# Swapping the value product and the transposes of the inverse softmax sums in a gated cross-attention block

### What is the reference?

```python
# attention; q = layernorm(x), k = v = context
q = rms_norm(q, q_norm_w);  k = rms_norm(k, k_norm_w)
q = q * cos + rotate_half(q) * sin          # and the same for k
scores = where(causal, einsum('bgnqd,bgkd->bgnqk', qg, k) * scale, -1e30)
attn = softmax(scores, axis=-1)
out = einsum('bgnqk,bgkd->bgnqd', attn, v)  # "the values"
x = x + tanh(g_xattn[0]) * (out @ w_out.T)
# feed-forward
X = layernorm(x).astype(float16)
D = gelu(X @ W0.T + bias0).astype(float16)
E = (D @ W1.T + bias1).astype(float16)
x = x + tanh(g_ffn[0]) * E
```

### What was edited?

In each period from sequence 4 on, `apply_values` is issued ahead of `transpose_inv_sum` on TensorE. The periods of sequences 0 to 3 (`first_period`) keep the old order. No wait, buffer or bank is changed, and no other engine's program.

```diff
@@ period(f, unit), TensorE
                 if f + 1 < SEQS:
                     transpose_qk(f + 1)
                 unit = fill(unit, units[2])
+                apply_values(f)
                 transpose_inv_sum(f)
-                apply_values(f)
                 unit = fill(unit, units[3])
                 if f > TILES:
                     transpose_x2(f - 1)
```

### Where does the old version spend its time?

How to read it: one execution, slowest core, us unless ns; L and a number is a source line. 1 busy time by engine, 2 the same in 40 slices (tenths; PEclk the granted TensorE clock), 3 DMA queues, 4 the chain that set the end, 5 groups by cost and what they waited for, 6 DMA issues and landing times.

```text
span 428.9 us, 8868 instructions
## 1 busy us (share of the span) xinstructions
PE 392.3 (91%) x3190; PEld 280.3 (65%) x3190; DVE 294.1 (69%) x1069; ACT 202.1 (47%) x677; POOL 160.1 (37%) x186
## 2 busy tenths in 40 slices
PE   8468866999999889989999999999999999999996
PEld 3244433478776555668877667678866766788884
DVE  5877745688978777979845886799747584562112
ACT  1625666276665547633373663733385361333000
POOL 5472111161946466515213745607024621010330
PEclk9758967999999999999999999999999999999999
DMA  6993000214204120133500132133610000220001
GB/s 194 290 385 131 18 21 6 98 61 150 98 2 139 50 72 2 42 90 110 169 29 18 57 116 71 57 117 99 199 51 2 27 25 26 75 98 2 24 24 49
DMA packets 33467, 35.28 MB, mean 82 GB/s; under 512 B 3216, under 2 KB 26896, under 8 KB 33296
## 3 DMA queue, kind: packets, MB, share of 16 engines
q1 hardware_dynamic: 32704, 34.62, 25.0%
q10 hardware_dynamic: 720, 0.10, 0.1%
HBM read 30.52 MB, written 4.19 MB: 81 GB/s over the span
## 4 chain that ended last, share of the span: by engine, by line
PE 55%; DVE 15%; ACT 11%; POOL 10%; issue 7%; DMA 1%; ACTq 0%; POOLq 0%; DVEq 0%
PE ps L928 22%; PE ps L951 13%; ACT probs_even L487 7%; PE ps L898 7%; PE ps L891 6%; POOL qk_sin L364 4%; DVE probs_t L632 2%; POOL qk_roped L376 2%; POOL qk_roped L372 2%; PE ps L875 2%; PE ps L863 2%; DVE w_lo L691 2%; DVE probs_even L622 1%; DVE w_lo L676 1%; DVE x_normed L670 1%
## 5 line engine op out<-in xcount | busy, mean ns | idle before, releaser
L951 PE MATMUL ps<-w_hi,hidden 128*128 128x512 f32 x256 | 108.2, 423 | 0.4 <-issue 0.4
L928 PE MATMUL ps<-x_t,w_hi 128*128 128x512 f32 x256 | 100.5, 392 | 1.4 <-ACT x_t L493 1.4
L951 PE MATMUL ps<-w_lo,hidden 128*128 128x512 f32 x256 | 100.2, 391 | 0.0
L928 PE MATMUL ps<-x_t,w_lo 128*128 128x512 f32 x256 | 99.7, 390 | 0.0
L487 ACT ACTIVATE probs_even<-probs_even,minus_max 128x128 f32<-128x128 f32 x224 | 86.6, 389 | 18.1 <-DVE minus_max L622 18.1
L401 POOL CAST hidden<-hidden 128x512 fp32r<-128x512 f16 x64 | 44.9, 714 | 91.8 <-ACT hidden L501 56.3
L501 ACT ACTIVATE hidden<-ps,bias 128x512 f16<-128x512 f32 x64 | 44.0, 688 | 70.4 <-PE ps L928 70.4
L898 PE MATMUL ps<-w_out,mixed_t 128*128 128x512 f32 x128 | 62.6, 635 | 3.1 <-DVE mixed_t L643 3.1
L951 PEld LDWEIGHTS ps<-w_hi,hidden 128*128 128x128 f32 x256 | 48.4, 189 | 15.7 <-issue 6.0
L676 DVE TENSOR_TENSOR w_lo<-w_raw,w_hi 128x512 fp32r<-128x512 f32 x64 | 53.2, 833 | 6.1 <-ACT w_hi L516 4.4
L928 PEld LDWEIGHTS ps<-x_t,w_hi 128*128 128x128 f32 x256 | 48.0, 188 | 12.5 <-ACT x_t L493 1.7
(11 more groups left out here) (70 smaller groups left out, 458.2 us busy)
## 6 DMA issues: line engine op xcount, KB each, us to landing
w_raw<-in_w_t SPq DMA_DIRECT2D x40, 512.0 KB, 4.0
x_ring<-in_x SPq DMA_DIRECT2D x16, 256.0 KB, 2.8
out<-x_ring SPq DMA_DIRECT2D x16, 256.0 KB, 2.0
ctx_ring<-in_ctx SPq DMA_DIRECT2D x16, 64.0 KB, 2.5
w_out<-in_w_out_t SPq DMA_DIRECT2D x1, 1024.0 KB, 10.7
keys_ring<-in_ctx SPq DMA_DIRECT2D x16, 64.0 KB, 2.0
keys_ring<-in_ctx SPq DMA_DIRECT2D x16, 48.0 KB, 1.8
keys_ring<-in_ctx SPq DMA_DIRECT2D x16, 32.0 KB, 2.2
```

What stands on the lines that cost most here:

```text
L928: last = nc.tensor.matmul(ps[:, FFN + f % 2, :], half[:, f % W0_RING, k, :], x_t[:, k, :], start=(k == 0 and half is w0_hi), stop=(k == KC ...
L951: last = nc.tensor.matmul(ps[:, FFN + t % 2, :], hidden[:, c % HIDDEN_RING, f % CHUNK, :], half[:, f * D:(f + 1) * D], start=(f == 0 and h ...
```

### What were the times without the change?

| what | before |
|---|---|
| median of 3 executions | 434.08 us (431.23 to 435.27) |
| the profiled execution | 430.71 us |
| its span in the profile | 428.9 us |
| TensorE matmul busy (PE) | 392.3 us, 91% |
| VectorE busy (DVE) | 294.1 us, 69% |
| ScalarE busy (ACT) | 202.1 us, 47% |
| GpSimd busy (POOL) | 160.1 us, 37% |
| mean granted TensorE clock | 0.96 of full |

### What did the forecast say?

The prediction took TensorE to be full from sequence 9, so a later division delays the kernel: 434.1 + 3.6 (six periods of 0.6) - 0.3 (period 4) = 437.4 us, with a range of 434.3 to 440.0 us.

### Did it help?

The kernel now needs 1.5% more time.

| what | before | after |
|---|---|---|
| median of 4 executions | 433.27 us (431.23 to 435.27) | 439.75 us (437.68 to 441.53) |
| ratio, 95% interval | 1 | 1.0148 (1.0078 to 1.0219) |
| the profiled execution | 430.71 us | 437.68 us |
| span in the profile | 428.9 us | 435.9 us |
| TensorE matmul busy | 392.3 us | 390.6 us |

The kernel became slower by about 6.4 us (1.48% of 433.27). Some executions run disturbed, at a lower granted clock and more than 1.5% longer; the ratios leave them out and the medians hold them. TensorE does the same work at nearly the same mean clock, so the difference is idle time of TensorE.

A forecast was written before the change was run, and what follows sets the result against it.

The forecast's parts named there:

- TensorE is full from sequence 9 on: From sequence 9 TensorE waits for nothing at the inverse sums, so the later division delays it and the scores behind it.
- these transposes already had no slack: Transposes of the normalised rows, from sequence 9: already waited for VectorE, with only one down-product unit ahead of them.
- The term that was too small: Periods 9 to 14: copy of the inverse sums no longer hidden under the values, 0.6 us each, 3.6 us in all.
- an overlap of the matmuls: Periods 9 to 14: division at about 279.0 in place of 278.3, taken as 0.6 us given some overlap.
- the 2.7 us of filled idle time: Sequences 4 to 8: comes back as a wait for normalised rows made behind division, so about nothing is gained.
- The faster case: Sequences 4 to 8 keep 2.7 us and later periods hide the copy behind the unit: 431.4 us.
- The small credit for period 4: Period 4, without transposes of normalised rows: some tenths may come back, 0.3 us subtracted in the sum.
- Period 15: Two down-product units stand ahead of the transposes of the normalised rows and can hide the delay; no cost was added.

### Why was the prediction right in its direction and too small in its size?

A period is the attention of one sequence. Times "from period 4 on" run from the transpose of the keys in that period, ahead of the first swapped steps, to the end of the kernel. A unit is four matmuls of the down product.

**What bounds it.** The prediction said that TensorE is full from sequence 9 on, so that a delay at the normalised rows is a delay of the kernel. That held. After the change TensorE waited about 1.0 us for the normalised rows in each of periods 9 to 14 (6.1 us in all), the periods of 15.62 us grew to 16.46 us and more, and these six hold 4.98 us of the loss. With the new order in periods 9 to 15 alone the kernel lost 5.1 us from period 4 on (ratio 1.022, 1.009 to 1.036). The prediction read from a weight load's idle time of 0.54 us that these transposes already had no slack. That held too: in the kernel before, with the rows normalised ahead of the division alone, the periods of 15.62 us shrank to 15.35 us.

**The main cause.** The inverse sums pass through three engines: TensorE transposes them, ScalarE copies them, VectorE divides with them. In the old order this went on under the value product. In the new order the copy starts only behind the values, and nothing hides it: the division starts 2.83 us after the block of the two steps begins, in place of 2.07 us. Behind the division, VectorE normalises the rows of the sequence before, and TensorE must transpose these after one more unit of the down product. With the normalisation moved ahead of the division, and the swap kept, this wait went away and 10.2 us with it (303.36 us from period 4 on in place of 313.54 us), although the division came as late as before that edit. That shows the path. Beside a control with the same edit and the old order (305.47 us), the swap costs nothing.

**In-order issue.** TensorE sat idle for about 1.0 us in each of periods 9, 10, 11, 13 and 14 too, where a unit of the down product, which does not use the normalised rows, stands right behind their transposes in its program. The Trainium skill, page "TensorE: Matmul & The Clock Gate", section on packing small matmuls, says that matmuls start and end in program order, a strict queue; the trace agrees, since in none of these periods did that unit go ahead of the waiting transposes.

**The term that was too small.** The prediction took 0.6 us for each of six periods, 3.6 us in all. It had 0.7 us from the rows and took 0.1 us off for an overlap of the matmuls. Measured were 0.83 us on average (4.98 / 6): 0.76 us from the order itself (2.83 - 2.07; values 1.43, transposes and hand-over 0.70, copy and hand-over 0.70) and 0.09 us since the values started 1.18 us behind the key transpose, where the inverse transposes had started 1.09 us behind it. An overlap did come, 0.07 us (the transposes began 1.43 us behind the start of values of 1.50 us), but the transposes and their hand-over then took 0.70 us in place of the 0.63 us put down for them, so it gave nothing. The hand-over behind a ScalarE copy of 0.60 us costs 0.10 us, which was left out.

**Sequences 4 to 8.** The prediction said that the 2.7 us of filled idle time come back as a wait for the normalised rows, since the division starts no earlier. That held: the division in period 7 came 3.09 us behind the key transpose in place of 3.02 us, and with the new order in periods 4 to 8 alone the ratio was 1.001 (0.995 to 1.007). The faster case, in which this time is kept and the later periods hide the copy, is refuted for this kernel. With the rows normalised ahead of the division a part of the time was kept: periods 5, 7 and 8 together took 1.67 us less with the new order than with the old one, in one trace of each. The small credit for period 4, which has no such transposes, was right: from its key transpose to period 5's normalised rows it took 23.27 us in place of 23.53.

**Period 15** was expected to hide the delay behind its two units. It did nearly, with 0.17 us more.

**Period 8** cost 0.89 us that no term had. There a VectorE instruction that adds the feed-forward result to the residual (L700) took 1.50 us in place of 0.75 and held up the exponentials' transposes, the residual and the key transpose behind it. It came in the two kernels that run the new order there with VectorE's old order, but a kernel with TensorE's old order had it in period 6, and the one with the new order and the rows normalised first did not have it. Whether it belongs to the change stays open. In sum: 4.98 + 0.17 + 0.89 + 0.07 - 0.26 = 5.85 us, the 5.9 us measured from period 4 on. The ratio puts the whole at 6.4 us, with an interval of 3.4 to 9.5 us, and the forecast of 3.3 us more lies just below it. The measured median of 439.75 us lies 0.25 us under the top of the stated range, and slower by over 1%, which had a chance of 0.40, came in place of within 1%, which had 0.56. So the path was foreseen, and that the range held is in part luck.

### What carries over to other kernels?

Before two steps on one engine are swapped to fill a gap, compare what hangs behind each of them. The step whose result must pass through another engine should go first if a step whose result is used directly can run over that hop; here a copy of 0.60 us came out from under a product of 1.50 us, in each period. And look at what stands behind the join in the other engine's program: moving an independent VectorE step of 0.54 us ahead of the division it didn't need was worth 10.2 us in the swapped kernel, where the swap had cost 5.9 us, and 2.2 us in the kernel before.

### What was not expected of the hardware?

VectorE's L700 (inputs `ffn16` and `x_ring`, both in SBUF, 128x512) overlapped GpSimd's pair of L364 in period 8 of all six traces. In four of them VectorE kept its 0.75 us and the pair took 2.25 us; in two, and in period 6 of a third, the pair took about 1.70 us and VectorE 1.50 us. These rows are of period 8 before the change:

```profile
178.84 2.25 POOL L364 TENSOR_TENSOR qk_sin<-qk_normed,rope_sin 128x320 f32<-128x320 f32 x2
179.60 0.75 DVE L700 SCALAR_TENSOR_TENSOR x_ring<-ffn,tanh_gates,x_ring 128x512 f32<-128x512 f16 x1
```

and these after it:

```profile
179.76 1.72 POOL L364 TENSOR_TENSOR qk_sin<-qk_normed,rope_sin 128x320 f32<-128x320 f32 x2
180.53 1.50 DVE L700 SCALAR_TENSOR_TENSOR x_ring<-ffn,tanh_gates,x_ring 128x512 f32<-128x512 f16 x1
...
184.49 0.65 DVE L650 SCALAR_TENSOR_TENSOR x_ring<-ps,tanh_gates,x_ring 128x512 f32<-128x512 f32 x1
```

In period 7, where no L700 runs, the pair took 1.71 to 1.73 us in all six. So one of the two engines pays 0.5 to 0.75 us for the overlap, and which one it is changes between runs. The start does not tell: VectorE began 0.75 to 0.77 us behind the pair each time. Either way both were done about 2.26 us after the pair began. In period 8 VectorE was on the chain, so the kernel lost 0.9 us when it paid. The Trainium skill, page "GPSIMD Engine Reference", section "Specifications", says that GpSimd shares its SBUF interfaces with VectorE and contends with VectorE instructions that have two SBUF inputs; L700 is one, and this trace agrees.

The same fork stands ahead of the change. GpSimd's L372 (128x640) starts 0.43 us ahead of VectorE's L691 (128x1024) in all six traces. In three it took 1.96 us and L691 2.60 us (the kernel before, among them), in the other three it took 3.69 us and L691 1.22 us (the kernel after, among them). These are the same three in which TensorE later waited 1.85 us ahead of period 4. That the one leads to the other is not shown. What decides who pays was not tried.
